# A graph network kernel: the node softmax of layer 1 taken for two pairs of graphs at once, with a third q-k-v slot and new engine sequences

## The chip, the cores and the metric

The kernel runs on all eight cores of one Trainium2 chip. Each core works on its own 16 graphs and never talks to another core. The metric is the device time in microseconds of the slowest core, as a median over executions.

## The reference

There are 128 graphs of 128 nodes with 256 features each. Four residual layers follow each other, each on the rectified layer norm of what the one before left:

```python
h = relu(layernorm(x)); x = x + relu(concat(h, adj @ h / deg) @ W.T)          # layer 0
h = relu(layernorm(x)); q, k = split(h @ W_qk.T); v = h @ W_v.T               # layer 1
w = sum((q @ k.T / 8) * adj, axis=-1); x = x + softmax(w, axis=nodes) * v
h = relu(layernorm(x)); x = x + gcn3(h, adj)                                  # layer 2: three graph convolutions
h = relu(layernorm(x)); x = x + relu(sum_k (T^k h) @ Wk + bk)                 # layer 3: T from attention, k = 0, 1, 2
```

The part that the change touches is the softmax of layer 1: each graph has one logit per node, and the softmax runs over its 128 nodes. So it is one row of 128 numbers for a graph, two rows for a pair of graphs.

## The kernel before

The 16 graphs of a core are eight pairs, j = 0 to 7. Everything of a pair (features, adjacency, its transpose) lies in one tile `given`, with nodes on partitions, and `xs` is the part of it that carries the residual stream. A pair goes through about 30 steps, and the steps of different pairs are interleaved. Each engine runs a list of steps written out by hand as a table of strings: TENSOR (TensorE, with the PSUM bank that a step uses behind the dot), SCALAR (ScalarE), VECTOR (VectorE) and GPSIMD (GpSimd). An entry such as `qkv0/3.2` is the step `qkv0` for pair 3 in bank 2. Engines meet by semaphores alone: `mm` counts what TensorE ended, `hi` the high halves, `read` what was read out of a bank, `got` the rest. A bank is free for its next user when the `read` of the user before has come (`wait_for_bank`). `DEPTH` gives the number of buffers of each kind, and `wait_slot` waits for the reader of the pair that had the buffer before.

Matrix products are made in three matmuls (`product`, L965 to L967) from operands split into a high and a low half: ScalarE copies the high half out of PSUM and VectorE subtracts it for the low half. Products with the plain adjacency (`spread`, L1129, and `adj_k`, L1141) and all transposes are single fp32 matmuls; a plain one shows as two records.

The node softmax of layer 1 takes these steps for every pair:

- TensorE `adj_k` (L1141) multiplies the adjacency with q and k; VectorE `adj_k` (L801) reduces it against q to `logit`, 128 nodes on partitions by 2 graphs.
- TensorE `logit_row` (L1148) transposes `logit` to 2 rows of 128, VectorE `logit_row` (L808) takes their negative maximum, ScalarE `softmax` (L576) the exponential with its sum.
- VectorE `quotient` (L813, L815) divides, TensorE `prob_col` (L1154) transposes back, VectorE `prob_column` (L820) copies the columns out, and `attend` (L825) adds probability times v to the residual.

After `attend`, layer 2 begins: `stats2` and `moments2` on VectorE, `rstd2` on GpSimd, `scale2` (L533) on ScalarE, and `near1` (L1129) on TensorE. At the other end of the kernel, layer 3 has for each pair TensorE `att_rows` (L1163), ScalarE's `att_rows` and `exponent` (L611, L618), VectorE's `alpha` and `row_inv`, ScalarE's `transition` (L623) and TensorE's `trans` (L1185).

At the start, pair 0 is handled in halves: VectorE `split_first` (L658) makes the low half of the aggregate weights, `turn_first` (L733) that of the transposed activations, `first_scale` (L727) the normalised input of the next transpose. FILL puts dummy transposes (L945) where TensorE waits.

## Time and profile before

| | us |
|---|---|
| median of 3 runs | 183.56 |
| lowest and highest run | 182.41, 183.85 |
| profiled execution | 183.48 |
| its span on the slowest core (core 1) | 181.5 |
| its span on the other seven cores | 180.1 to 180.8 |

The page of the profile, from which some rows below are taken, describes one execution on its slowest core. The span runs from the first to the last instruction, and the time of an execution holds about 2 us around it. Busy times are in us. The matmuls of TensorE overlap, so the duration of a record (0.27 us and more) is not what it costs: that is the time from the start of one to the start of the next. L numbers are lines of the kernel before.

### The profile page before, as it was taken

How to read it: one execution, taken by the hardware profiler on the slowest of the kernel's cores; microseconds unless marked ns; L12 is line 12 of the kernel's file. 1: busy time of each engine (PE TensorE's matmuls, PEld its weight loads, DVE VectorE, ACT ScalarE, POOL GpSimd, SP SyncE). 2: the span in 40 equal slices, each digit the busy share in tenths (PEclk: the TensorE clock that was granted, in tenths of full speed). 3: DMA queues.
4: the chain of work that ended last, by engine and by line, in shares of the span. 5: the costliest groups of instructions: out<-in, count | busy, mean ns of one | idle time of the engine just before them, and what ended most of it. 6: DMA issues, size and time to landing. Idle time of an engine off the chain costs nothing.

```text
span 181.5 us, 4277 instructions; the slowest of 8 cores (180.1 to 181.5 us)
## 1 busy us (share of the span) xinstructions
PE 174.6 (96%) x1407; PEld 173.1 (95%) x1407; DVE 141.3 (78%) x479; ACT 118.9 (65%) x282; POOL 89.5 (49%) x162
## 2 busy tenths in 40 slices
PE   6699999999999999999999999999999999999993
PEld 6599998999999999999999999999999999999992
DVE  2597998998989797999995977885656964875563
ACT  3238788668776749578859577696865476478610
POOL 2255878837647448616353207281073208963052
PEclk9969999999999999999999999999999999999999
DMA  6899991000000000000000000000001101003013
GB/s 156 243 290 327 359 240 69 2 4 0 4 2 0 0 4 0 2 4 0 0 2 4 0 4 0 0 4 0 2 4 59 58 4 60 0 4 116 0 58 116
DMA packets 5636, 9.96 MB, mean 55 GB/s; under 512 B 752, under 2 KB 2416, under 8 KB 5616
## 3 DMA queue, kind: packets, MB, share of 16 engines
q1 hardware_dynamic: 5328, 9.31, 16.3%
q10 hardware_dynamic: 288, 0.39, 0.7%
q8 instruction: 11, 0.18, 0.4%
q14 instruction: 9, 0.07, 0.1%
HBM read 7.61 MB, written 2.10 MB: 53 GB/s over the span
## 4 chain that ended last, share of the span: by engine, by line
PE 85%; POOL 4%; DMA 3%; DVE 3%; ACT 1%; issue 1%; ACTq 0%; POOLq 0%; DVEq 0%
PE bank L965 22%; PE bank L966 22%; PE bank L967 22%; PE bank L1129 8%; PE bank L983 5%; DMA qkv_s<-in_packed_dram 3%; PE bank L1141 2%; POOL given L432 1%; POOL rstd L397 1%; PE bank L1185 1%; PE bank L1163 1%; ACT z_s L533 1%; PE bank L945 1%; PE bank L1148 0%; PE bank L1154 0%
## 5 line engine op out<-in xcount | busy, mean ns | idle before, releaser
L391 POOL TENSOR_SCALAR var_eps<-mean_var 128x2 f32<-128x2 f32 x30 | 7.0, 234 | 52.5 <-DVE mean_var L697 51.8
L965 PE MATMUL bank<-w_hop_lo,hT_hi_s 128*128 128x256 f32 (+1 forms) x96 | 27.8, 290 | 0.0
L966 PE MATMUL bank<-w_hop_hi,hT_lo_s 128*128 128x256 f32 (+1 forms) x96 | 27.0, 281 | 0.0
L967 PE MATMUL bank<-w_hop_hi,hT_hi_s 128*128 128x256 f32 (+1 forms) x96 | 27.0, 281 | 0.0
L397 POOL TENSOR_TENSOR rstd<-var_eps,minus_half 128x2 f32<-128x2 f32 x30 | 22.9, 764 | 0.7
L689 DVE BATCH_NORM_STATS2 stats<-given 128x6 f32<-128x256 f32 x60 | 22.1, 410 | 0.5 <-POOL given L432 0.3
L533 ACT ACTIVATE z_s<-given,shift,rstd 128x256 f32<-128x256 f32 x32 | 17.5, 601 | 3.1 <-POOL shift L411 3.1
L965 PEld LDWEIGHTS bank<-w_hop_lo,hT_hi_s 128*128 128x128 f32 x96 | 18.1, 189 | 0.1
L966 PEld LDWEIGHTS bank<-w_hop_hi,hT_lo_s 128*128 128x128 f32 x96 | 18.2, 190 | 0.0
L967 PEld LDWEIGHTS bank<-w_hop_hi,hT_hi_s 128*128 128x128 f32 x96 | 18.1, 188 | 0.0
L454 POOL TENSOR_TENSOR given<-floored_s,given 128x512 f32<-128x512 f32 x7 | 9.0, 1289 | 17.9 <-DVE floored_s L902 17.9
L773 DVE TENSOR_TENSOR near_lo_s<-bank,near_hi_s 128x512 fp32r<-128x512 f32 x16 | 10.8, 683 | 4.6 <-ACT near_hi_s L505 4.6
L983 PE MATMUL bank<-ident,z_s 128*128 128x128 f32 x92 | 13.7, 273 | 0.1
L505 ACT ACTIVATE near_hi_s<-bank 128x512 fp32r<-128x512 f32 x16 | 9.4, 593 | 6.5 <-PE bank L1129 6.5
L432 POOL TENSOR_TENSOR given<-sage_relu_s,given 128x512 f32<-128x512 f32 x8 | 10.3, 1292 | 4.5 <-ACT sage_relu_s L559 4.5
L781 DVE SCALAR_TENSOR_TENSOR hT_lo_s<-bank,hT_hi_s 128x512 fp32r<-128x512 f32 x16 | 10.8, 677 | 2.0 <-ACT hT_hi_s L505 2.0
L505 ACT ACTIVATE hT_hi_s<-bank 128x512 fp32r<-128x512 f32 x16 | 9.6, 597 | 3.1 <-PE bank L983 2.5
L965 PE MATMUL bank<-w_qkv_lo,hT_hi_s 128*128 128x384 f32 x32 | 11.3, 353 | 0.0
L983 PEld LDWEIGHTS bank<-ident,z_s 128*128 128x128 f32 x92 | 10.6, 141 | 0.5 <-issue 0.3
L902 DVE TENSOR_TENSOR floored_s<-bank,minus_bias_diff 128x256 f32<-128x256 f32 x16 | 6.7, 422 | 5.4 <-PE bank L967 5.3
L966 PE MATMUL bank<-w_qkv_hi,hT_lo_s 128*128 128x384 f32 x32 | 10.8, 337 | 0.0
L967 PE MATMUL bank<-w_qkv_hi,hT_hi_s 128*128 128x384 f32 x32 | 10.8, 337 | 0.0
(169 smaller groups left out, 667.1 us busy)
## 6 DMA issues: line engine op xcount, KB each, us to landing
given<-in_packed_dram SPq DMA_DIRECT2D x4, 512.0 KB, 10.2
out_dram<-given SPq DMA_DIRECT2D x7, 256.0 KB, 2.0
z_s<-in_packed_dram SPq DMA_DIRECT2D x4, 256.0 KB, 10.9
given<-in_packed_dram SPq DMA_DIRECT2D x7, 128.0 KB, 6.3
given<-in_packed_dram SPq DMA_DIRECT2D x2, 384.0 KB, 7.8
hid_s<-in_packed_dram SPq DMA_DIRECT2D x2, 256.0 KB, 12.0
floored_s<-in_packed_dram SPq DMA_DIRECT2D x2, 256.0 KB, 10.7
qkv_s<-in_packed_dram SPq DMA_DIRECT2D x1, 384.0 KB, 8.5
```

The costliest lines, as they stand in the source:

```text
L397: nc.gpsimd.tensor_tensor(rstd[l][j][:], var_eps[l][j][:], minus_half[:], ALU.pow).then_inc(got[f"rstd{l}"], 1)
L432: nc.gpsimd.tensor_tensor(xs[j], sage_relu[j][:], xs[j], ALU.add).then_inc(got["x1"], 1)
L505: nc.scalar.activation(halves[j][0][:], view(held or step, j, *dims), func).then_inc(hi[step], 1)
L533: last = nc.scalar.activation(z[l][j][:, g, :], xs[j][:, g, :], func, bias=shift[l][j][:, g:g + 1], scale=factor[:, g:g + 1])
L689: last = nc.vector.bn_stats(stats[l][j][:, g, :], xs[j][:, g, :])
L773: nc.vector.tensor_tensor(l[:], view(held or step, j, *dims), h[:].bitcast(F32), ALU.subtract).then_inc(read[step], 1)
L781: nc.vector.scalar_tensor_tensor(l[:].rearrange("p a b c -> p (a b c)"), view(step, j, 2 * fc * P), 0.0, h[:].bitcast(F32).rearrange("p a ...
L965: nc.tensor.matmul(out_ap, lh, rl, start=start, stop=False, skip_group_check=True)
L966: nc.tensor.matmul(out_ap, ll, rh, start=False, stop=False, skip_group_check=True)
L967: return nc.tensor.matmul(out_ap, lh, rh, start=False, stop=stop, skip_group_check=True)
L983: last = nc.tensor.transpose(v[:, g, c, :], z[l][j][:, g, c * P:(c + 1) * P], ident[:])
L1129: last = nc.tensor.matmul(v[:, c, g, :], h[j][:, g, c * P:(c + 1) * P], adj_t_sb[j][:, g, :], start=True, stop=True)
```

## The change

Pairs are put in groups: 0 and 1 alone, then 2 and 3, 4 and 5, 6 and 7 together. The logits of a group lie side by side, up to four columns, so one `logit_row` transposes up to four rows, one maximum, one exponential and one division serve them, and one `prob_col` transposes them back. The index of `logit_row`, `softmax`, `quotient` and `prob_col` in the tables is now that of the group, 0 to 4. TensorE's `logit_row` waits for the logits of the last pair in the group, and `attend` of either pair waits for the group's columns. `qkv` has three buffers instead of two. The buffer `qk_prod` waits for VectorE's own step two pairs before instead of the transpose. All four tables are new.

```diff
+GROUPS = ((0,), (1,), (2, 3), (4, 5), (6, 7))
+GROUP_OF = {j: k for k, members in enumerate(GROUPS) for j in members}
...
-    "prob": 2, "z0": 2, "hT0": 3, "adjT_split": 8, "sage_y": 3, "sage_relu": 2, "z1": 2, "hT1": 2, "qkv": 2,
+    "prob": 2, "z0": 2, "hT0": 3, "adjT_split": 8, "sage_y": 3, "sage_relu": 2, "z1": 2, "hT1": 2, "qkv": 3,
...
 TENSOR = """
-    turn_first/0.4 turn_first/1.5 node_deg/1.0 sage_y/0.5 self1/0.3 turn0/1.6 self0/0.7 sage0/0 sage1/0 self0/1.5
+    turn_first/0.7 turn_first/1.2 node_deg/1.6 sage_y/0.5 self1/0.6 turn0/1.0 self0/0.1 sage0/0 sage1/0 self1/1.0
...
-        logit = per_pair("logit", [P, 2])
-        minus_max = per_pair("minus_max", [2, 1])
-        prob_sum = per_pair("prob_sum", [2, 1])
-        prob_inv = per_pair("prob_inv", [2, 1])
-        prob_col = per_pair("prob_col", [P, 2])
+        rows = 2 * max(len(members) for members in GROUPS)
+        logit_of_group = per_pair("logit", [P, rows])
+        minus_max = per_pair("minus_max", [rows, 1])
+        prob_sum = per_pair("prob_sum", [rows, 1])
+        prob_inv = per_pair("prob_inv", [rows, 1])
+        prob_col_of_group = per_pair("prob_col", [P, rows])
+
+        def of_pair(whole, j):
+            at = 2 * GROUPS[GROUP_OF[j]].index(j)
+            return whole[GROUP_OF[j]][:, at:at + 2]
+
+        logit = [of_pair(logit_of_group, j) for j in range(pairs)]
+        prob_col = [of_pair(prob_col_of_group, j) for j in range(pairs)]
...
-            def softmax(j):
-                act.wait_ge(got["minus_max"], j + 1)
-                wait_slot(act, "prob", j, mm["prob_col"])
-                if j < DEPTH["prob"]:
+            def softmax(k):
+                act.wait_ge(got["minus_max"], k + 1)
+                wait_slot(act, "prob", k, mm["prob_col"])
+                if k < DEPTH["prob"]:
                     act.wait_ge(const_made, CONSTANTS)
-                nc.scalar.activation(prob[j][0:2, :], view("logit_row", j, P)[0:2, :], ACT.Exp, bias=minus_max[j][:, 0:1],
-                                     accum_out=prob_sum[j][:, 0:1]).then_inc(got["prob"], 1)
+                n = 2 * len(GROUPS[k])
+                nc.scalar.activation(prob[k][0:n, :], view("logit_row", k, P)[0:n, :], ACT.Exp,
+                                     bias=minus_max[k][0:n, 0:1],
+                                     accum_out=prob_sum[k][0:n, 0:1]).then_inc(got["prob"], 1)
...
-                wait_slot(dve, "qk_prod", j, mm["logit_row"])
+                wait_slot(dve, "qk_prod", j, read["adj_k"])
...
-            def logit_row(j):
-                dve.wait_ge(mm["logit_row"], j + 1)
-                nc.vector.reduce_max(minus_max[j][:], view("logit_row", j, P)[0:2, :], AX_X,
+            def logit_row(k):
+                dve.wait_ge(mm["logit_row"], k + 1)
+                n = 2 * len(GROUPS[k])
+                nc.vector.reduce_max(minus_max[k][0:n, :], view("logit_row", k, P)[0:n, :], AX_X,
                                      negate=True).then_inc(got["minus_max"], 1)
 
-            def quotient(j):
-                dve.wait_ge(got["prob"], j + 1)
-                nc.vector.reciprocal(prob_inv[j][:], prob_sum[j][:]).then_inc(got["prob_inv"], 1)
-                dve.wait_ge(got["prob_inv"], j + 1)
-                nc.vector.tensor_scalar(prob[j][0:2, :], prob[j][0:2, :], prob_inv[j][:, 0:1], None,
+            def quotient(k):
+                n = 2 * len(GROUPS[k])
+                dve.wait_ge(got["prob"], k + 1)
+                nc.vector.reciprocal(prob_inv[k][0:n, :], prob_sum[k][0:n, :]).then_inc(got["prob_inv"], 1)
+                dve.wait_ge(got["prob_inv"], k + 1)
+                nc.vector.tensor_scalar(prob[k][0:n, :], prob[k][0:n, :], prob_inv[k][0:n, 0:1], None,
                                         ALU.mult).then_inc(got["prob_norm"], 1)
 
-            def prob_column(j):
-                dve.wait_ge(mm["prob_col"], j + 1)
-                nc.vector.tensor_copy(prob_col[j][:], view("prob_col", j, P)[:, 0:2]).then_inc(read["prob_col"], 1)
+            def prob_column(k):
+                dve.wait_ge(mm["prob_col"], k + 1)
+                n = 2 * len(GROUPS[k])
+                nc.vector.tensor_copy(prob_col_of_group[k][:, 0:n],
+                                      view("prob_col", k, P)[:, 0:n]).then_inc(read["prob_col"], 1)
 
             def attend(j):
-                dve.wait_ge(read["prob_col"], j + 1)
+                dve.wait_ge(read["prob_col"], GROUP_OF[j] + 1)
...
-                free_bank("logit_row", j)
-                pe.wait_ge(read["adj_k"], j + 1)
-                nc.tensor.transpose(view("logit_row", j, P)[0:2, :], logit[j][:], ident[:]).then_inc(mm["logit_row"], 1)
-
-            def prob_column(j):
-                free_bank("prob_col", j)
-                pe.wait_ge(got["prob_norm"], j + 1)
-
-                nc.tensor.transpose(view("prob_col", j, P), prob[j][:], ident[:]).then_inc(mm["prob_col"], 1)
+            def logit_row(k):
+                free_bank("logit_row", k)
+                pe.wait_ge(read["adj_k"], GROUPS[k][-1] + 1)
+                n = 2 * len(GROUPS[k])
+                nc.tensor.transpose(view("logit_row", k, P)[0:n, :], logit_of_group[k][:, 0:n],
+                                    ident[:]).then_inc(mm["logit_row"], 1)
+
+            def prob_column(k):
+                free_bank("prob_col", k)
+                pe.wait_ge(got["prob_norm"], k + 1)
+
+                nc.tensor.transpose(view("prob_col", k, P), prob[k][:], ident[:]).then_inc(mm["prob_col"], 1)
```

What moves in the order is shown at three places. The first is the start of VectorE's sequence, from the split of the aggregate weights on; `hT0_lo_s0` is the low half of the transposed activations of pair 0, `z0_s0` its normalised input. Before:

```order
L658 TENSOR_TENSOR w_agg_lo<-qkv_s1,w_agg_hi 128x256
L733 SCALAR_TENSOR_TENSOR hT0_lo_s0<-bank4,hT0_hi_s0 128x256
L658 TENSOR_TENSOR w_agg_lo<-qkv_s1,w_agg_hi 128x256
L721 TENSOR_TENSOR rstd_deg<-rstd0,deg_floor 128x1
L727 TENSOR_SCALAR z0_s0<-given_0,mean_var0,rstd_deg 128x256
L704 BN_STATS stats0<-given_1 128x6 x2
L709 BN_AGGR mean_var0<-stats0 128x2
L714 TENSOR_SCALAR var_eps0<-mean_var0 128x1
L709 BN_AGGR mean_var0<-stats0 128x2
L733 SCALAR_TENSOR_TENSOR hT0_lo_s0<-bank5,hT0_hi_s0 128x256
```

And now:

```order
L668 TENSOR_TENSOR w_agg_lo<-qkv_s1,w_agg_hi 128x256 x2
L731 TENSOR_TENSOR rstd_deg<-rstd0,deg_floor 128x1
L737 TENSOR_SCALAR z0_s0<-given_0,mean_var0,rstd_deg 128x256
L714 BN_STATS stats0<-given_1 128x6 x2
L719 BN_AGGR mean_var0<-stats0 128x2
L743 SCALAR_TENSOR_TENSOR hT0_lo_s0<-bank7,hT0_hi_s0 128x256
L724 TENSOR_SCALAR var_eps0<-mean_var0 128x1
L719 BN_AGGR mean_var0<-stats0 128x2
L743 SCALAR_TENSOR_TENSOR hT0_lo_s0<-bank2,hT0_hi_s0 128x256
```

The first low half of the activations has moved from between the two splits to behind the statistics of pair 1.

The second place is on TensorE, at `adj_k` of pair 3 (the row that reads `given_3`). Before, the transpose of a softmax that follows is the way back of pair 2, and the twelve products of the aggregate of pair 7 begin:

```order
L1141 MATMUL bank7<-qkv_s1,given_3 128x128 x2
L1154 MATMUL bank4<-ident,prob_s0 128x128
L965 MATMUL bank3<-w_agg_lo,hT0_hi_s1 128x256
L966 MATMUL bank3<-w_agg_hi,hT0_lo_s1 128x256
L967 MATMUL bank3<-w_agg_hi,hT0_hi_s1 128x256
L965 MATMUL bank3<-w_agg_lo,hT0_hi_s1 128x256
```

Now `near1` of pair 0 follows, then the transpose of the logits of pairs 2 and 3, then the self product of pair 7:

```order
L1155 MATMUL bank0<-qkv_s0,given_3 128x128 x2
L1143 MATMUL bank2<-given_0,z2_s0 128x128 x4
L1163 MATMUL bank3<-ident,logit 4x128
L979 MATMUL bank6<-w_self_lo,hT0_hi_s1 128x256
L980 MATMUL bank6<-w_self_hi,hT0_lo_s1 128x256
L981 MATMUL bank6<-w_self_hi,hT0_hi_s1 128x256
```

The logits of pair 3 were transposed 12 products and one transpose behind `adj_k`; now one step of four matmuls (eight records) stands between.

The third place is on ScalarE, from the exponential of pair 2 on. Before:

```order
L576 ACTIVATE prob_s0,prob_sum<-bank6,minus_max 2x128
L559 ACTIVATE sage_relu_s0<-bank0,deg_inv 128x256
L490 ACTIVATE w_hop2_hi<-z3_s0 128x2x256
L581 ACTIVATE hid_s0<-hid_s0 128x512
L551 ACTIVATE sage_y_hi_s1<-bank3,deg_inv 128x256 x2
L533 ACTIVATE z2_s1<-given_1,shift2,rstd2 128x256 x2
```

And now, where the exponential is that of pairs 2 and 3:

```order
L585 ACTIVATE prob_s0,prob_sum<-bank3,minus_max 4x128
L541 ACTIVATE z2_s1<-given_1,shift2,rstd2 128x256 x2
L591 ACTIVATE hid_s0<-hid_s0 128x512
L513 ACTIVATE near1_hi_s0<-bank3 128x512
L567 ACTIVATE sage_relu_s1<-bank0,deg_inv 128x256
L575 ACTIVATE qkv_s1<-bank7 128x384
```

The layer-2 scaling of pair 1 (`z2_s1`) was the fifth instruction behind the exponential; now it is the next one.

## Rows read from the trace of the kernel before

**Rows 1.** The page, part 1: busy us, share, instructions.
```profile
PE 174.6 (96%) x1407; PEld 173.1 (95%) x1407; DVE 141.3 (78%) x479; ACT 118.9 (65%) x282; POOL 89.5 (49%) x162
```
**Rows 2.** The waits of TensorE: engine, line, releaser: us, times, longest.
```profile
PE bank L1001 <- DVE z_s L727: 1.9, 1, 1.9
```
**Rows 3.** Windows of core 1: us, busy (count) of each engine, clock, DMA share, GB/s.
```profile
core 1: us, PE busy (x) PEld busy (x) DVE busy (x) ACT busy (x) POOL busy (x), PEclk, DMA share, GB/s
10.00:15.00 5.00, 5.00 (x34) 5.00 (x34) 4.52 (x20) 2.39 (x7) 3.46 (x8) 0.70 0.96 310
50.00:60.00 10.00, 10.00 (x80) 9.95 (x79) 9.31 (x35) 7.32 (x17) 6.46 (x11) 1.00 0.00 1
```
**Rows 4.** The chain that ended last, 28 to 33 us: start, us, what.
```profile
31.12 0.44 PE bank L983 x4
...
31.67 0.63 PE bank L983 x4
```
**Rows 5.** Timeline of TensorE around a logit transpose: start us, us, line.
```profile
58.80 0.28 PE L967 MATMUL bank<-w_agg_hi,hT_hi_s 128*128 128x256 f32 x1
58.92 0.27 PE L1148 MATMUL bank<-ident,logit 128*2 128x128 f32 x1
58.94 0.42 PE L965 MATMUL bank<-w_qkv_lo,hT_hi_s 128*128 128x384 f32 x1
59.20 0.34 PE L966 MATMUL bank<-w_qkv_hi,hT_lo_s 128*128 128x384 f32 x1
```
**Rows 6.** Timeline of TensorE ahead of the first sage product of pair 0.
```profile
15.11 0.28 PE L967 MATMUL bank<-w_self_hi,hT_hi_s 128*128 128x256 f32 x1
15.48 0.36 PE L965 MATMUL bank<-sage_y_lo_s,adjT_split_hi_s 128*128 128x256 f32 x1
```
**Rows 7.** Timeline at 28 us: VectorE's low half and TensorE behind it.
```profile
27.84 0.86 DVE L791 SCALAR_TENSOR_TENSOR sage_y_lo_s<-bank,deg_inv,sage_y_hi_s 128x256 fp32r<-128x256 f32 x2
...
28.03 0.60 PE L983 MATMUL bank<-ident,z_s 128*128 128x128 f32 x4
...
28.75 0.39 PE L965 MATMUL bank<-w_self_lo,hT_hi_s 128*128 128x256 f32 x1
```
**Rows 8.** The cores: span and mean granted clock.
```profile
core 1: 181.5 us, clock 0.991
core 2: 180.5 us, clock 1.000
```
**Rows 9.** The groups of TensorE: the logit transposes (busy us, mean ns).
```profile
L1148 PE MATMUL bank<-ident,logit 128*2 128x128 f32 x8 | 2.2, 272 | 0.0
```
**Rows 10.** The groups of VectorE and ScalarE in the softmax.
```profile
L815 DVE TENSOR_SCALAR prob_s<-prob_s,prob_inv 2x128 f32<-2x128 f32 x8 | 2.3, 283 | 0.3
L808 DVE TENSOR_REDUCE minus_max<-bank 2x1 f32<-2x128 f32 x8 | 2.2, 273 | 1.9 <-PE bank L1148 1.9
L820 DVE COPY prob_col<-bank 128x2 f32<-128x2 f32 x8 | 1.2, 145 | 0.8 <-PE bank L1154 0.6
L813 DVE RECIPROCAL prob_inv<-prob_sum 2x1 f32<-2x1 f32 x8 | 1.0, 131 | 0.0
...
L576 ACT ACTIVATE prob_s<-bank,minus_max 2x128 f32<-2x128 f32 x8 | 2.7, 343 | 0.0
```
**Rows 11.** Timeline of VectorE at the start: the two weight splits.
```profile
7.60 0.42 DVE L658 TENSOR_TENSOR w_agg_lo<-qkv_s,w_agg_hi 128x256 fp32r<-128x256 f32 x1 [1.23 <-ACT w_agg_hi L494]
...
8.28 0.41 DVE L658 TENSOR_TENSOR w_agg_lo<-qkv_s,w_agg_hi 128x256 fp32r<-128x256 f32 x1
```
**Rows 12.** Timeline at adj_k of pair 3, TensorE and VectorE.
```profile
56.94 0.61 PE L1141 MATMUL bank<-qkv_s,given 128*128 128x128 f32 x4
...
58.12 0.07 DVE L801 DVE_READ_ACCUMULATOR2_ANT logit<- 128x1 f32 x1
```
**Rows 13.** Timeline at the attention rows of pair 5, TensorE and ScalarE.
```profile
159.37 0.38 PE L1163 MATMUL bank<-ident,att_col 128*128 128x128 f32 x2
...
161.85 0.69 ACT L623 ACTIVATE alpha_s<-alpha_s,row_inv 128x128 f32<-128x128 f32 x2
```

More of the change, by code:

```diff
@@ L76 @@
-    scale3/6 diff_z/4 turn3/6 diff_y0/5 att_rows/5 diff_y1/5 exponent/5 scale3/7 transition/5 turn3/7 att_rows/6
-    diff_y0/6 trans/5 exponent/6 diff_y1/6 transition/6 diff_y0/7 diff_z/5 att_rows/7 trans/6 exponent/7 diff_y1/7
-    transition/7 diff_z/6 trans/7 diff_z/7
+    split_first/0 split_first/1 turn_first/0 adj_hi/0 turn_first/1 adj_hi/1 split/1 sage_y/0 adj_hi/2 turn0/1 split/2
+    scale0/2 sage0/0 sage1/0 turn0/2 scale0/3 sage_y/1 turn0/3 adj_hi/3 sage_y/2 scale0/4 sage0/1 sage1/1 sage_y/3
@@ new lines @@
+    turn0/4 sage0/2 sage1/2 adj_hi/4 adj_hi/5 turn1/0 scale0/5 sage1/3 sage0/3 sage_y/4 qkv0/0 qkv1/0 split/3 turn0/5
+    turn1/1 sage0/4 sage_y/5 qkv1/1 sage1/4 softmax/0 split/4 qkv0/1 turn1/2 adj_hi/6 scale0/6 sage0/5 turn0/6
+    scale0/7 turn1/3 softmax/1 split_att/0 adj_hi/7 qkv1/2 sage1/5 qkv0/2 split/5 turn0/7 qkv0/3 sage_y/6 scale2/0
+    sage_y/7 qkv1/3 sage0/6 turn1/4 split/6 near1/0 sage1/6 softmax/2 scale2/1 hid1/0 near1/1 sage0/7 qkv0/4 near2/0
+    split/7 turn1/5 qkv1/4 sage1/7 hid1/1 hid2/0 hid2_hi/0 qkv1/5 split/8 near2/1 scale2/2 supp3/0 near1/2 qkv0/5
@@ L79 @@
+    diff_z/7
 """.split()
 VECTOR = """
[L81 to L84 removed]
@@ L85 @@
-    stats0/3 degree/3 moments0/3 degree_inv/3 turn0/2 stats1/0 degree/4 sage_y/1 moments1/0 stats0/4 stats0/5 scale1/0
-    moments0/4 turn0/3 split/2 degree_inv/4 moments0/5 sage_y/2 turn1/0 degree/5 stats1/1 sage_y/3 degree_inv/5
-    moments1/1 degree/6 stats0/6 moments0/6 scale1/1 turn0/4 degree/7 degree_inv/6 turn0/5 turn1/1 degree_inv/7
-    stats0/7 adj_k/0 stats1/2 sage_y/4 moments1/2 moments0/7 bias/0 scale1/2 logit_row/0 adj_k/1 stats1/3 moments1/3
-    quotient/0 sage_y/5 scale1/3 turn1/2 prob_col/0 logit_row/1 attend/0 stats1/4 turn0/6 quotient/1 split/3 stats2/0
@@ L105 @@
[L105 to L109 removed]
+    first_stats/0 first_moments/0 first_var/0 degree/0 degree_inv/0 first_factor/0 first_scale/0 first_stats/1
@@ new lines @@
+    first_moments/1 first_var/1 split_first/0 split_first/1 first_factor/1 first_scale/1 first_stats/2 first_stats/3
+    first_moments/2 turn_first/0 first_var/2 first_moments/3 turn_first/1 degree_inv/1 first_factor/2 first_var/3
+    first_scale/2 split/1 first_factor/3 stats0/2 first_scale/3 moments0/2 degree/2 sage_y/0 degree_inv/2 turn0/1
+    stats0/3 moments0/3 degree/3 degree_inv/3 split/2 turn0/2 degree/4 stats0/4 degree_inv/4 moments0/4 degree/5
+    sage_y/1 turn0/3 stats1/0 moments1/0 stats0/5 moments0/5 sage_y/2 degree_inv/5 scale1/0 sage_y/3 stats0/6 turn0/4
@@ new lines @@
+    stats1/1 turn1/0 moments1/1 degree/6 moments0/6 stats1/2 stats0/7 sage_y/4 moments1/2 scale1/1 degree/7 moments0/7
+    degree_inv/6 turn0/5 adj_k/0 turn1/1 split/3 stats1/3 degree_inv/7 scale1/2 logit_row/0 sage_y/5 moments1/3
+    quotient/0 bias/0 scale1/3 turn1/2 adj_k/1 logit_row/1 turn0/6 split/4 stats1/4 prob_col/0 turn1/3 attend/0
+    stats2/0 moments1/4 adj_k/2 quotient/1 moments2/0 stats1/5 turn0/7 sage_y/6 prob_col/1 scale1/4 attend/1 stats2/1
+    moments2/1 sage_y/7 adj_k/3 turn1/4 split_att/0 logit_row/2 moments1/5 near1/0 split/5 hid1/0 quotient/2 scale1/5
```

122 lines of the change are left out of this document (54 added, 68 removed).

## The prediction

> **What bounds the kernel now.** I read the page first: TensorE is busy 174.6 of 181.5 us [rows 1]. A busy share alone could hide waiting, so next come the waits of TensorE: the only one behind another engine's result is 1.9 us at the start [rows 2]. In the window from 50 to 60 us TensorE is busy for all ten, and VectorE, the next fullest, for 9.31 [rows 3]. The chain that ended last then gives the pace: four fp32 records of 128 columns take 0.44 us, so 0.11 us each [rows 4]; a 256-column product costs 0.12 us start to start, from 58.80 to 58.92 [rows 5]. So the kernel is a dense stream of matmuls: only removed matmul time, or a removed gap in that stream, shortens it. The gaps I find on TensorE after the first 10 us are small: at 15.11 the next product starts after 0.37 us instead of 0.12, so 0.25 us lost [rows 6]; at 28.03 four transposes of 0.44 us are followed at 28.75, so 0.28 us lost [rows 7]; at 31.67 four transposes take 0.63 instead of 0.44, 0.19 us lost [rows 4]. From there on the steps follow each other at the pitch of their records. Last the cores: 181.5 us for core 1 against 180.5 for core 2, with a clock of 0.991 against 1.000 [rows 8]; the window from 10 to 15 us on core 1 has a granted clock of 0.70 [rows 3].
>
> The sum is made against the profiled execution, 183.48 us, which is its span of 181.5 and 1.98 around it. The median of the runs is 183.56, so 0.1 us above; I treat them as one.
>
> **The change, part by part.**
>
> *Transposes removed.* Eight logit transposes [rows 9] and as many probability transposes, one of each for a pair, become five and five: six records less. What one costs is seen where it stands between products: the logit record starts at 58.92, the next product at 58.94, but the second one only at 59.20, 0.26 later, where a 384-column product takes 0.18 (0.12 times 384/256) [rows 5]; 0.02 + 0.26 - 0.18 is 0.10 us, near the pitch above. The transpose of four rows sends 128 columns as before, and its record is no longer. Six times 0.11 is 0.67 us, all on the engine that bounds: -0.67.
> The Trainium skill, "TensorE: Matmul & The Clock Gate", section "Back-to-back issue gap", has a stream of 128-column matmuls at some 81 ns each; by that the six would be worth 0.49 us, an estimate of that page. The rows with 0.11 us decide here. The same page, section "Seeing it yourself" (its warning on the peak-current limiter), has a die at 13/16 of the clock when three cores run dense matmuls. By that all TensorE work, the removed part too, would cost more; this case's rows disagree, with a clock of 1.000 on core 2.
>
> *VectorE and ScalarE work removed.* Three groups less: a maximum 0.27, a reciprocal 0.13, a scaling 0.28 and a copy 0.14 us on VectorE, 0.83 together, 2.5 us in all; an exponential of 0.34 on ScalarE, 1.0 us in all [rows 10]. Neither engine bounds, and TensorE's stream hides the work: 0. Without that cover it would be 2.5 us, in the stretches where VectorE is at 9.3 of 10.
>
> *Third q-k-v slot and the wait on the product buffer.* No row shows TensorE or ScalarE waiting for an attend that frees a slot. The slot lets pairs 2 and 3 stand together; alone it is worth 0.
>
> *Start of VectorE's sequence.* The second half of the split of the aggregate weights now stands ahead of the low half of the first transposed activations. The first split runs from 7.60 for 0.42 us and the second starts at 8.28 [rows 11]; with nothing between them it can start at about 8.05. So the second z is ready 0.2 us sooner and TensorE's wait of 1.9 shrinks by that. But the moved instruction comes back ahead of the next variance, which feeds pair 1. I take -0.1 of a range from -0.2 to +0.4 (the duration of one such instruction).
>
> *Sage of pair 0.* The low half of sage_y now stands ahead of the degree floor and reciprocal of pair 2 (0.2 and 0.17 us for such instructions). The 0.25 us lost at 15.11 shrinks: -0.2, between 0 and -0.25.
>
> *The two gaps near 28 and 31 us* (0.28 and 0.19) stood where a step took a bank or a z just freed. In the new sequence the transposes of pair 4 come earlier and the first layer-1 transposes later, with more products in between. I count half: -0.2, between 0 and -0.47.
>
> *New close places.* After the k projection of pair 3 the joint logit transpose of pairs 2 and 3 follows with only eight records between, 0.89 us less a switch: about 0.81. What must happen in it is read from the same step before: the four records of the k projection start at 56.94 and end near 57.4, VectorE's second readout of the logits starts at 58.12 and takes 0.07 [rows 12], so 0.8 us, and the hand-over comes on top: +0.1 with a free VectorE. VectorE is the fullest here; a low half of sage_y ahead of it, 0.86 us [rows 7], would add that. I take +0.2, from 0 to 1.0. At the end of the kernel, attention rows to transition: the two transposes start at 159.37 and the last ScalarE step runs from 161.85 for 0.69 us [rows 13], so it ends 3.0 us after TensorE was free for the next step (159.5). Between the two places pair 7 now has 24 products and two transposes, 24 x 0.12 + 0.2 = 3.1 us (36 products, 4.5 us, before), and pair 6 has 27 products and two transposes, 3.4 us, with a ScalarE copy of another pair inside the chain. I take +0.2, from 0 to 0.8.
>
> *The rest of the order.* A stream without gaps can't gain there, only lose: 0, up to +1.7, two such low halves.
>
> Sum: -0.67 - 0.1 - 0.2 - 0.2 + 0.2 + 0.2 = -0.77, so 183.48 - 0.77 = 182.7 us.
>
> **The rivals.**
> *The half-speed stretch goes away: 181.8.* Core 1 is 1.0 us longer than core 2 and has the only window of 0.70. It came right after TensorE had waited 1.9 us. If that wait ends 0.2 sooner and no core falls to the lower level (1.2 GHz), the slowest core is some 0.9 us shorter: 182.7 - 0.9 = 181.8. For it: the lowest run before is 182.41, 1.1 us under the median. Against: the wait hangs on a load that differs from core to core, and eight cores try. By the clock page of the Trainium skill, section "What's actually happening", idleness lowers the clock to half and activity releases it; the trace agrees in that the dip follows the wait, and that 1.7 us still remain speaks against the rival.
> *The early gaps are all won, and nothing is lost later: 181.9.* -0.67 - 0.2 - 0.25 - 0.47 = -1.6. For it: all three gaps have their releaser moved ahead. Against: the new order has its own places like them. With the stretch gone too it would be 181.0.
> *Nothing comes of it: 183.5.* The new close places eat what the transposes give: 0.8 more than I counted; the upper ends of the two close places would do it.
> *Slower: scale 2 of pair 1 stuck behind the joint softmax, 185.3.* In ScalarE's new sequence the layer-2 scaling of pair 1 stands directly behind the exponential of pairs 2 and 3, which waits for the joint transpose, which waits for the k projection of pair 3. From the end of that projection: logits 0.8, transpose 0.3, maximum 0.27, exponential and readout 0.52, scaling 1.2, hand-overs 0.2, together 3.3 us. TensorE has, until it wants the result, eight records (0.9), a transpose (0.1), six products of 256 (0.7) and six of 384 (1.0), and twelve of 256 (1.4): 4.1 us. So it holds by 0.8 us. Each further VectorE instruction ahead of the logits or of the maximum counts in full beyond that. It makes the kernel slower than before from 0.8 + 0.77 = 1.6 us of queueing; with four low halves of 0.86 ahead, 3.4 us, 2.6 reach TensorE and the end is 185.3. Against it: VectorE lost 0.83 us of work here.
>
> **How the numbers follow.** Forecast 182.7: 0.48. Stretch gone or all gaps won (181.0 to 181.9): 0.29. Nothing comes of it (183.5): 0.13. Slower, 185.3: 0.10. About one per cent is what a measurement of this kernel tells from no change: faster is below 181.7, slower above 185.4. Of the 0.29 some 0.22 falls below 181.7, and 0.05 of the forecast: faster 0.27. Of the last case 0.06 lies above 185.4. The rest is 0.67. The range goes from 181.0, the far end of the gains, to 184.6, the forecast with the upper ends of both close places and some of the rest.
>
> **What the profile after would show.** Right: five logit and five probability records of 0.27 us on TensorE; 0.6 to 0.7 us less from the first dense step to the last; the wait for z near 1.7 us; the gap before the first sage product near 0.05 to 0.1. Wrong: a gap of over 0.5 us before the joint logit transpose or the hop transposes of pairs 6 and 7; an idle TensorE row between 45 and 60 us; a ScalarE wait for the maximum with the scaling of pair 1 behind it; a clock other than 1.000 on a core that had it, which would move the time and tell nothing of the change.

## The result: 0.9 per cent less, and more of it on an undisturbed core than in the median

| | before | after |
|---|---|---|
| median of the executions, us | 182.72 (20) | 181.53 (20) |
| lowest, us | 182.20 | 180.60 |
| profiled execution, us | 183.48 | 180.60 |
| its spans on the eight cores, us | 180.1 to 181.5 | 177.9 to 178.7 |
| median span of cores at a clock of 0.997 or more (before: from the runs below) | 180.4 | 178.4 |

The ratio after to before is 0.991, with an interval of 0.989 to 0.993: 1.2 us off the median, where the forecast had 0.8. Executions in which a whole die ran slow (a granted clock down to 0.82), or that lay over 1.5 per cent above the fastest, count in the medians of the times but not in the ratios, in the spans and in the counts of cores. The last line is the one to explain, since a clock that falls on one of eight cores lifts the median and says nothing of the change: an undisturbed core became 2.0 us shorter. In both kernels, nearly half of the executions have a core that runs at half clock for a few microseconds near the start; its span is then some 1.6 us longer, and it usually sets the time.

The profile after, first the page, part 1 (it answers to [rows 1]):

```profile
PE 171.3 (96%) x1401; PEld 169.6 (95%) x1401; DVE 139.9 (78%) x467; ACT 118.3 (66%) x276; POOL 87.4 (49%) x162
```

The six records are gone (1407 to 1401), and TensorE's share is the same 96%. The waits of TensorE (answers to [rows 2]):

```profile
PE bank L1015 <- DVE z_s L737: 2.0, 2, 1.9
...
PE bank L979 <- issue: 0.3, 1, 0.3
PE bank L979 <- DVE sage_y_lo_s L801: 0.2, 1, 0.2
```

The wait for z did not shrink on this core, and two short ones stand on the list that were not there. The prediction called the wait for z the only one behind another engine; there is a second, 1.5 us for GpSimd's identity matrix at the very start, and it is the same in both kernels. The windows of core 1 (answer to [rows 3]) and the cores (answer to [rows 8]):

```profile
10.00:15.00 5.00, 4.51 (x36) 4.08 (x36) 4.93 (x22) 3.25 (x7) 2.73 (x7) 1.00 1.02 305
50.00:60.00 10.00, 10.00 (x86) 9.98 (x85) 9.26 (x29) 6.87 (x17) 6.64 (x13) 1.00 0.00 1
```

```profile
core 1: 178.7 us, clock 1.000
core 2: 178.6 us, clock 1.000
```

Core 1 has a clock of 1.00 from 10 to 15 us, where it had 0.70. That is 1.0 of the 2.9 us between the two profiled executions, and it is chance: the wait ahead of it was 1.9 us in both, and the runs below have such stretches in both kernels. Between 50 and 60 us the stream has no gap in either kernel. The groups of the joint softmax (answers to [rows 9, 10]):

```profile
L585 ACT ACTIVATE prob_s<-bank,minus_max 4x128 f32<-4x128 f32 (+1 forms) x5 | 1.8, 353 | 0.9 <-DVE minus_max L819 0.8
L827 DVE TENSOR_SCALAR prob_s<-prob_s,prob_inv 4x128 f32<-4x128 f32 (+1 forms) x5 | 1.4, 284 | 0.2
L1163 PE MATMUL bank<-ident,logit 128*4 128x128 f32 (+1 forms) x5 | 1.4, 272 | 0.0
...
L819 DVE TENSOR_REDUCE minus_max<-bank 4x1 f32<-4x128 f32 (+1 forms) x5 | 1.4, 270 | 0.7 <-PE bank L1163 0.7
```

Four rows cost what two did: 272 ns against 272 for the transpose, 284 against 283 for the scaling. ScalarE now does wait for the maximum, 0.8 us in all. It waits 0.18 us for pair 0 and 0.61 us for the group of pairs 4 and 5:

```profile
78.60 0.36 ACT L585 ACTIVATE prob_s<-bank,minus_max 4x128 f32<-4x128 f32 x1 [0.61 <-DVE minus_max L819]
```

TensorE has no wait there. At the first new close place, where the prediction feared this wait, there is none (TensorE, then VectorE, then ScalarE):

```profile
54.26 0.60 PE L1155 MATMUL bank<-qkv_s,given 128*128 128x128 f32 x4
54.70 1.06 PE L1143 MATMUL bank<-given,z_s 128*128 128x128 f32 x8
55.59 0.27 PE L1163 MATMUL bank<-ident,logit 128*4 128x128 f32 x1
55.62 0.36 PE L979 MATMUL bank<-w_self_lo,hT_hi_s 128*128 128x256 f32 x1
...
58.84 1.05 PE L1143 MATMUL bank<-given,z_s 128*128 128x128 f32 x8
```

```profile
55.19 0.08 DVE L811 DVE_READ_ACCUMULATOR2_ANT logit<- 128x1 f32 x1
...
55.93 0.27 DVE L819 TENSOR_REDUCE minus_max<-bank 4x1 f32<-4x128 f32 x1
```

```profile
56.64 0.34 ACT L585 ACTIVATE prob_s<-bank,minus_max 4x128 f32<-4x128 f32 x1
...
56.99 1.08 ACT L541 ACTIVATE z_s<-given,shift,rstd 128x256 f32<-128x256 f32 x2
```

The logits of pair 3 are there at 55.27, and TensorE comes to their transpose at 55.59: 0.32 us to spare, no wait. The scaling of pair 1 behind the joint exponential ends at 58.07, and TensorE wants it at 58.84: 0.77 us to spare. The second close place, ScalarE's last step for pair 7 and the transposes behind it:

```profile
168.44 0.70 ACT L633 ACTIVATE alpha_s<-alpha_s,row_inv 128x128 f32<-128x128 f32 x2 [0.60 <-DVE row_inv L907]
```

```profile
169.42 0.38 PE L1201 MATMUL bank<-ident,alpha_s 128*128 128x128 f32 x2
```

It ends at 169.14, 0.28 us before TensorE arrives. For the gaps of [rows 6, 7] the start of TensorE's stream and one later place:

```profile
11.53 0.28 PE L981 MATMUL bank<-w_agg_hi,hT_hi_s 128*128 128x256 f32 x1
12.11 0.35 PE L979 MATMUL bank<-w_self_lo,hT_hi_s 128*128 128x256 f32 x1 [0.30 <-issue]
...
13.98 0.28 PE L981 MATMUL bank<-w_self_hi,hT_hi_s 128*128 128x256 f32 x1
14.45 0.35 PE L979 MATMUL bank<-sage_y_lo_s,adjT_split_hi_s 128*128 128x256 f32 x1 [0.19 <-DVE sage_y_lo_s L801]
...
15.97 0.28 PE L981 MATMUL bank<-w_self_hi,hT_hi_s 128*128 128x256 f32 x1
...
16.32 0.63 PE L997 MATMUL bank<-ident,z_s 128*128 128x128 f32 x4
...
31.52 0.60 PE L997 MATMUL bank<-ident,z_s 128*128 128x128 f32 x4
31.87 0.36 PE L979 MATMUL bank<-w_self_lo,hT_hi_s 128*128 128x256 f32 x1
```

Less the 0.12 us of a product, 0.46 us are lost ahead of the first self product, 0.35 ahead of the first sage product and 0.23 ahead of the transposes of pair 2. At 31.52 four transposes are followed after 0.35 us, as tight as any: in the kernel before it was 0.72 at 28.03 [rows 7]. For the gap of [rows 6] the kernel before has to be read on a core at full clock too, here core 3, where it is 0.75 less 0.12, so 0.63 us:

```profile
13.70 0.28 PE L967 MATMUL bank<-w_self_hi,hT_hi_s 128*128 128x256 f32 x1
14.45 0.35 PE L965 MATMUL bank<-sage_y_lo_s,adjT_split_hi_s 128*128 128x256 f32 x1 [0.47 <-DVE sage_y_lo_s L791]
```

The first loss after is VectorE's. The releaser "issue" names no engine, but the timeline of VectorE has the split of the self weights ending at 12.01, and TensorE starts 0.10 later:

```profile
7.25 0.75 DVE L668 TENSOR_TENSOR w_agg_lo<-qkv_s,w_agg_hi 128x256 fp32r<-128x256 f32 x2
...
9.69 0.39 DVE L743 SCALAR_TENSOR_TENSOR hT_lo_s<-bank,hT_hi_s 128x256 fp32r<-128x256 f32 x1
...
11.33 0.68 DVE L663 TENSOR_TENSOR w_self_lo<-z_s,w_self_hi 128x512 fp32r<-128x512 f32 x1
```

### The profile page after: what moved, and what is told of

It reads as the page before. It is cut to its first block, busy times and chain, and to the rows that moved or that the text cites. A ratio compares the mean times of both kernels' runs of the same rounds, so it can differ in the third digit from the quotient of the medians.

```text
span 178.7 us, 4236 instructions; the slowest of 8 cores (177.9 to 178.7 us)
## 1 busy us (share of the span) xinstructions
PE 171.3 (96%) x1401; PEld 169.6 (95%) x1401; DVE 139.9 (78%) x467; ACT 118.3 (66%) x276; POOL 87.4 (49%) x162
## 4 chain that ended last, share of the span: by engine, by line
PE 89%; DVE 4%; DMA 3%; issue 1%; POOL 1%; SPq 0%; DVEq 0%
PE bank L979 24%; PE bank L981 24%; PE bank L980 24%; PE bank L1143 8%; PE bank L997 6%; DMA given<-in_packed_dram 3%; PE bank L1155 2%; PE bank L1201 1%; PE bank L1179 1%; POOL rstd L426 1%; DVE stats L714 1%; DVE z_s L737 1%; DVE floored_s L916 0%; DVE sage_y_lo_s L801 0%; PE bank L1190 0%
## 5 line engine op out<-in xcount | busy, mean ns | idle before, releaser
L405 POOL TENSOR_TENSOR rstd<-var_eps,minus_half 128x2 f32<-128x2 f32 x30 | 22.0, 732 | 0.7
L440 POOL TENSOR_TENSOR given<-sage_relu_s,given 128x512 f32<-128x512 f32 x8 | 10.3, 1292 | 7.4 <-ACT sage_relu_s L567 7.3
L575 ACT ACTIVATE qkv_s<-bank 128x384 f32<-128x384 f32 x16 | 7.7, 485 | 4.2 <-PE bank L981 4.1
```

The costliest lines, as they stand in the source:

```text
L405: nc.gpsimd.tensor_tensor(rstd[l][j][:], var_eps[l][j][:], minus_half[:], ALU.pow).then_inc(got[f"rstd{l}"], 1)
L440: nc.gpsimd.tensor_tensor(xs[j], sage_relu[j][:], xs[j], ALU.add).then_inc(got["x1"], 1)
```

## The experiments

Each kernel stands beside executions of the kernel before on the same chip. "Undisturbed span" is the median over all cores of its executions with a clock of 0.997 or more; for the kernel before it was 180.3 to 180.4 us on all three chips, so it tells tenths that the time of the slowest core hides. Pitch is the mean time from start to start of the 256-column products that stand between two others, worked out from the records of a profile behind 30 us, the longest left out; with all of them it is 117.9 ns after, 118.4 before and 118.6 at offset 0 (below), so only differences of some tenths between kernels count. "Stream" is the time from the first aggregate product to the last record of TensorE, as a median over the undisturbed cores of a profile: it leaves out the start, where the loads arrive sooner or later by chance, and lies within 0.2 us of the median on most cores. It is 166.7 us before and 165.1 after, 1.65 us less.

**The changed kernel again.** No edit.

> The changed kernel once more, beside the kernel before on the same chip. In the profiled executions TensorE's stream from its first to its last record was 2.05 us shorter, while the medians of the runs differ by 1.2 us. Theory A (the stream is really 2 us shorter on every core, and dips of the clock on one core lift the slowest core's time in many executions of the changed kernel): cores with a clock of 0.999 or more are 1.8 to 2.2 us shorter than those of the kernel before, the slowest core only 1.0 to 1.5. Theory B (part of the 2 us was the chip of that profile): undisturbed cores differ by 1.0 to 1.4 us and the pitch of the 256-column products, 118.7 ns before and 118.05 after in the two profiles, is equal.

Measured: 180.62 against 182.87 us, ratio 0.986 (0.982 to 0.990); undisturbed span 178.3 against 180.4; pitch 117.4 against 118.1 ns. Stream 165.09 us, as in the first profile. Theory A holds for the undisturbed cores, and the pitch is no matter of the chip; its 1.0 to 1.5 us for the slowest core were too low. The median gains 1.2 us in one set and 2.2 in the other, largely by how many executions have a core at half clock (9 of 18 with the change in the first set, 1 of 6 in this one). With such a core the median was 181.83 us in the first set (9 executions), without one 180.97 (9); for the kernel before on this chip it was 184.04 (6) and 182.58 (15).

**The six transposes put back as dummies.**

```diff
-FILL = {("turn_first", 1): 9, ("node_deg", 1): 2, ("sage_y", 0): 2, ("sage0", 0): 0}
+FILL = {("turn_first", 1): 9, ("node_deg", 1): 2, ("sage_y", 0): 2, ("sage0", 0): 0,
+        ("logit_row", 2): 1, ("logit_row", 3): 1, ("logit_row", 4): 1,
+        ("prob_col", 2): 1, ("prob_col", 3): 1, ("prob_col", 4): 1}
```

> The changed kernel with one dummy fp32 transpose of 128 columns ahead of each of the three joint logit and the three joint probability transposes, so the six records that the grouping removed stand again. If a record costs its pitch wherever it stands: 0.6 to 0.7 us longer than the changed kernel (6 x 0.11), on every core. If the removed records had been partly hidden by waits: 0.2 to 0.4. If the grouping saves more than its records (VectorE's and ScalarE's part): this one still shows only 0.67, and the rest must show elsewhere.

Measured: undisturbed span 179.05, so 0.7 us more than with the change (178.3); 182.42 us, ratio 0.996 (0.993 to 0.999). The stream is 165.72 us, 0.63 more. A record costs its pitch: the term of 0.67 stands.

**All the removed work put back, on every engine.** To the dummies came a second maximum, exponential, reciprocal, scaling and readout in each joint group, into a tile of their own.

```diff
+                if k >= 2:
+                    nc.vector.reduce_max(twice[0:n, k - 2, P + 2:P + 3], view("logit_row", k, P)[0:n, :], AX_X, negate=True)
                 nc.vector.reduce_max(minus_max[k][0:n, :], view("logit_row", k, P)[0:n, :], AX_X,
...
```

> The changed kernel with the six dummy transposes and, for each of the three joint groups, a second maximum, exponential, reciprocal, scaling and readout into a scratch buffer: all the work that the grouping removed, on all engines, in the new sequences. The prediction put VectorE's 2.5 us and ScalarE's 1.0 us at nothing. If it is hidden: the span of the kernel with the dummies alone (179.1 us on undisturbed cores, against 178.4), within 0.1 us. If VectorE's load reaches TensorE: 0.3 to 2.5 us longer, with gaps between 40 and 110 us.

Measured: undisturbed span 179.0, with the dummies alone 179.05 on another chip; the streams are 165.71 and 165.72 us. VectorE's and ScalarE's work is hidden entirely; ratio to before 0.994 (0.991 to 0.996).

**The third slot alone,** in the kernel before.

```diff
-    ..., "qkv": 2,
+    ..., "qkv": 3,
```

> The kernel before with three q-k-v buffers instead of two and nothing else: the slot alone. The prediction had 0 for it. What is open: in the profiles the 256-column products of the kernel before start 118.1 ns apart, those of every kernel with the change 117.4, which over the whole stream is some 0.9 us that no term of the prediction holds. Theory A (the pitch depends on where the buffers lie, and the third slot moves those behind it): the pitch falls towards 117.4 and undisturbed cores are 0.5 to 0.9 us under the 180.4 us of the kernel before. Theory B (it depends on the order of the work): pitch 118.1, span within 0.1 us of 180.4.

Measured: undisturbed span 180.25 against 180.3, pitch 118.1, stream 166.66 against 166.74, ratio 1.002 (0.999 to 1.005). The slot is worth nothing by itself, and the third slot's shift of the buffers behind it does not set the pitch.

**Grouping in the old order.** Groups of pairs 2 and 3, and of 4 and 5, in the sequences of the kernel before, with three q-k-v slots; the layer-2 scaling of pair 4 goes three steps back on ScalarE, and the attends and statistics of pairs 2 and 4 stand by those of 3 and 5.

```diff
-GROUPS = ((0,), (1,), (2, 3), (4, 5), (6, 7))
+GROUPS = ((0,), (1,), (2, 3), (4, 5), (6,), (7,))
```

> Grouping without a new order: the sequences of the kernel before, with one softmax for pairs 2 and 3 and one for 4 and 5 at the place of the later pair, pairs 6 and 7 alone, three q-k-v slots. Four transposes less. If the records alone count: 4 x 0.11 = 0.44 us less than the kernel before. If the sequences have to be made for it: the attend of pair 4 comes late for its first layer-2 spread, with 15 records (1.8 us) to hide 3.5 us of VectorE, GpSimd and ScalarE work, so a gap of 1 to 2 us there and a time 0.5 to 1.5 us above the kernel before. The pitch of the products beside it: 117.4 if the buffers' places set it, 118.1 if the order does.

Measured: 190.44 us, ratio 1.040 (1.035 to 1.045), 6.9 us more than before. The groups of TensorE show where:

```profile
L1144 PE MATMUL bank<-given,z_s 128*128 128x128 f32 x64 | 9.5, 296 | 4.9 <-issue 4.9
```

TensorE stands 3.9 us ahead of the spread of pair 4 and 1.0 ahead of that of pair 2. The releaser is not named, but ScalarE's scaling of pair 4 comes late by as much, behind four attends in a row on VectorE and then GpSimd:

```profile
95.07 1.09 ACT L542 ACTIVATE z_s<-given,shift,rstd 128x256 f32<-128x256 f32 x2 [3.72 <-POOL shift L420]
```

The lower clock follows, and each of the 48 cores of the six executions has a mean of 0.963 to 0.991 (windows of core 5: us, length, busy and count of each engine, clock, DMA share, GB/s):

```profile
70.00:100.00 30.00, 25.05 (x191) 24.63 (x190) 21.72 (x69) 18.32 (x39) 15.98 (x30) 0.92 0.00 1
100.00:130.00 30.00, 30.00 (x249) 29.99 (x248) 22.61 (x72) 21.91 (x52) 10.40 (x20) 0.96 0.00 1
```

The expectation of 1 to 2 us of gap was too low by half or more, it had none ahead of pair 2, and it left the clock out. Four transposes are worth 0.44 us; what makes the group pay is an order that keeps other work between it and its readers. One thing did not fit with the old order: the pitch was 117.5.

**One unused tile of 128 bytes in the kernel before.**

```diff
         row_inv = per_pair("row_inv", [P, 2])
+        sb("gap", [P, 32])
```

> The kernel before with one unused tile of 128 bytes a partition allocated ahead of the z buffers, nothing else. In the change the logit and probability columns of a pair grow from two to four values, which moves every activation buffer behind them (z, hT, adjT_split, sage_y, near, support, diff) up by 128 bytes a partition, from offset 224 to offset 96 in a block of 256; the weights stay. The kernel with three slots alone moved near and diff by 3072 bytes, a multiple of 256, and kept a pitch of 118.1 ns; the grouping in the old order had 117.5. Theory A (the place of the activation buffers sets the pitch): with this tile alone the pitch of the 256-column products falls from 118.1 to 117.4 ns, gaps stay as they are, and undisturbed cores end 0.7 to 1.0 us under the kernel before (180.35). Theory B (something else in the changed code sets it): pitch 118.1, span 180.2 to 180.5.

Measured: pitch 117.5 ns, undisturbed span 179.9 against 180.35, stream 166.28 against 166.74, ratio 0.997 (0.994 to 1.001). Theory A, though with 0.45 us instead of 0.7 to 1.0. On TensorE the transposes of alpha show it, for the same order of work (core 2, count, shortest, median and longest duration, first and last start). The kernel before:

```profile
L1148 PE MATMUL bank<-ident,logit x8: 270/270/273, 35.0 to 104.3; 128*2 128x128 f32 x8
...
L1185 PE MATMUL bank<-ident,alpha_s x16: 270/272/274, 109.3 to 170.6; 128*128 128x128 f32 x16
```

and with the tile:

```profile
L1149 PE MATMUL bank<-ident,logit x8: 270/272/273, 35.1 to 104.1; 128*2 128x128 f32 x8
...
L1186 PE MATMUL bank<-ident,alpha_s x16: 271/273/274, 109.0 to 170.2; 128*128 128x128 f32 x16
```

From the first logit transpose to the last of alpha 135.6 us become 135.1.

**The same tile in the changed kernel,** which takes its buffers back to where they were.

> The changed kernel with the same unused tile of 128 bytes, which brings its activation buffers back to offset 224 as in the kernel before. Theory A (place of the buffers): the pitch rises to 118.1 ns and undisturbed cores take 0.7 to 1.0 us more than 178.4. Theory B: 117.4 and 178.3 to 178.5.

Measured: pitch 118.1, undisturbed span 179.1, 0.7 us more than 178.4 (on another chip); stream 165.69 us, 0.60 more; ratio to before 0.994 (0.990 to 0.998). The same stretch takes 132.4 us in the changed kernel, run again:

```profile
L1163 PE MATMUL bank<-ident,logit x5: 270/272/273, 36.5 to 89.6; 128*4 128x128 f32 x3, 128*2 128x128 f32 x2
...
L1201 PE MATMUL bank<-ident,alpha_s x16: 270/272/274, 106.3 to 168.9; 128*128 128x128 f32 x16
```

and 133.1 with the tile:

```profile
L1164 PE MATMUL bank<-ident,logit x5: 270/272/273, 36.7 to 90.1; 128*4 128x128 f32 x3, 128*2 128x128 f32 x2
...
L1202 PE MATMUL bank<-ident,alpha_s x16: 270/272/273, 106.9 to 169.8; 128*128 128x128 f32 x16
```

So a part of the gain, 0.46 to 0.60 us, is a side effect: two small tiles grew by 64 bytes each and moved the buffers behind them.

**The start of VectorE undone,** with the matching swap on ScalarE.

```diff
-    first_moments/1 first_var/1 split_first/0 split_first/1 first_factor/1 first_scale/1 ...
+    first_moments/1 first_var/1 split_first/0 turn_first/0 split_first/1 first_factor/1 first_scale/1 ...
```

> The changed kernel with the start of VectorE's and ScalarE's sequences as before: first split, low half of the first activations, second split. The prediction had +0.1 us for this (from -0.4 to +0.2). By the traces: the second z comes some 0.3 us later, and the new wait of 0.44 us ahead of the first self product shrinks or goes, since the split of the self weights stands behind less. Theory A (one gain taken back by the other): within 0.15 us of the changed kernel. Theory B (z alone counts): 0.3 us longer. Theory C (the new wait outweighs): 0.1 to 0.2 us shorter.

Measured: undisturbed span 178.4 against 178.3, 182.11 us, ratio 0.993 (0.989 to 0.998). Theory A has the number, within 0.1 us. Its reason fits on five of the seven undisturbed cores: the loss ahead of the first self product is 0.32 to 0.35 us there, where seven of eight with the change have 0.43 to 0.46, and the stream is 164.94 us, 0.15 less. On the other two it is 0.50 and 0.58. That the second z comes later in exchange can't be told from the arrival of the loads. Core 3:

```profile
11.21 0.27 PE L981 MATMUL bank<-w_agg_hi,hT_hi_s 128*128 128x256 f32 x1
11.65 0.35 PE L979 MATMUL bank<-w_self_lo,hT_hi_s 128*128 128x256 f32 x1 [0.17 <-issue]
```

Its profile also has the lower clock in the making, on core 2. TensorE is idle for 2.2 of the 3.5 us up to 10.3, and then (us, length, busy and count, clock, DMA share, GB/s):

```profile
6.80:10.30 3.50, 1.26 (x10) 1.00 0.98 317
10.30:14.00 3.70, 3.70 (x21) 0.54 1.01 314
```

The granted clock is 1.00 in the idle stretch and 0.54 behind it, which is mostly the level of 1.2 GHz: 21 records in 3.7 us, where core 1 above has 36 in 5.0. By the Trainium skill, "TensorE: Matmul & The Clock Gate", section "What's actually happening", a clock gate halves TensorE's clock after idleness, and activity lifts it again. The trace agrees in that the stretch at 0.54 follows the idle one.

**The order at sage undone.**

```diff
-    ... degree/2 sage_y/0 degree_inv/2 ...
+    ... degree/2 degree_inv/2 sage_y/0 ...
```

> The changed kernel with the degree floor and reciprocal of pair 2 back ahead of the low half of sage_y of pair 0. The prediction priced the move at -0.2 us. If that holds: the gap ahead of the first sage product grows from 0.35 us to 0.55 to 0.65, and undisturbed cores end 0.2 to 0.3 us later. If a later wait on the same engine (0.23 us ahead of the transposes of pair 2) takes the difference up: under 0.1 us longer.

Measured: undisturbed span 178.4, on another chip than the changed kernel's 178.3 and 178.4; ratio 0.991 (0.988 to 0.995). The timeline of core 0:

```profile
13.78 0.28 PE L981 MATMUL bank<-w_self_hi,hT_hi_s 128*128 128x256 f32 x1
14.64 0.35 PE L979 MATMUL bank<-sage_y_lo_s,adjT_split_hi_s 128*128 128x256 f32 x1 [0.58 <-DVE sage_y_lo_s L801]
...
16.02 0.28 PE L981 MATMUL bank<-w_self_hi,hT_hi_s 128*128 128x256 f32 x1
16.14 0.61 PE L997 MATMUL bank<-ident,z_s 128*128 128x128 f32 x4
```

The first gap grows by 0.39 us (0.86 against 0.47) and the one ahead of the transposes of pair 2 goes (0.12 against 0.35). From the first self product to those transposes it is 4.23 us (from 11.91) against 4.21 with the change (12.11 to 16.32). VectorE makes both inputs; what one wins the other loses. The stream has 165.09 us in both.

**A longer fill:** 17 dummies ahead of the second z in place of 9.

> The changed kernel with 17 instead of 9 dummy transposes ahead of the wait for the second z: 8 x 0.11 = 0.88 us more of dense records in a wait that lasted 1.07 us on the quickest core and 2.0 on the slowest. Theory A (the half-speed stretch follows TensorE's idle time): undisturbed cores keep their span within 0.1 us, the granted clock stays at 1.00 on nearly all cores, and the median of the slowest core falls by 0.5 to 0.9 us. Theory B (the stretch has nothing to do with the idle time): as many cores with a clock under 0.995 as in the changed kernel, time within 0.2 us. Theory C (the load comes sooner than the dummies end): up to 0.3 us longer.

Measured: 180.80 us, 180.62 to 181.05, ratio 0.986 (0.982 to 0.990); undisturbed span 178.55, 0.2 more. No core of 48 had a stretch of the lower clock. Theory A on the clock, but not on the median, which is 0.2 us longer instead of 0.5 to 0.9 shorter: the changed kernel beside it had only 2 such cores of 48, so there was little to win.

**Buffers at offset 0, with the longer fill,** by a tile of 160 bytes.

```diff
+        sb("gap", [P, 40])
```

> The changed kernel with an unused tile of 160 bytes, so that the activation buffers start at offset 0 of a block of 256, and with 17 dummy transposes ahead of the second z as in the longer fill. If the pitch depends on how many blocks a read touches, it is at its best here: under 117.4 ns, span up to 0.8 us under 178.6. If only offset 224 was bad and others are alike: pitch 117.4, span 178.5 to 178.7. The fill: with 48 cores more, none or one at the lower clock for a stretch, where the kernels with 9 dummies had about one core in ten, so the median of the slowest core stays within 0.6 us above the median span.

Measured: pitch 118.25 ns, undisturbed span 179.3, stream 165.90 (165.09 with the longer fill alone), 182.15 us, ratio 0.994 (0.990 to 0.998). Both theories fall: offset 96 is the good place of the three tried, and 0 is no better than 224. Two cores of 72 had a short stretch.

**The start reordered against both waits,** in the kernel of the last experiment.

```diff
-    turn_first/0.7 turn_first/1.2 node_deg/1.6 sage_y/0.5 self1/0.6 turn0/1.0 self0/0.1 sage0/0 sage1/0 self1/1.0
+    turn_first/0.7 turn_first/1.2 node_deg/1.6 sage_y/0.5 self1/0.6 self0/0.1 turn0/1.0 sage0/0 sage1/0 self1/1.0
...
-    ... degree_inv/1 first_factor/2 first_var/3 first_scale/2 split/1 first_factor/3 stats0/2 first_scale/3 moments0/2 degree/2 sage_y/0 degree_inv/2
+    ... degree_inv/1 first_var/3 split/1 first_factor/2 first_scale/2 first_factor/3 stats0/2 first_scale/3 moments0/2 sage_y/0 degree/2 degree_inv/2
```

> The same as the aligned one with the longer fill, and the start reordered against the two waits of VectorE's making: TensorE does the self product of the second graph of pair 0 ahead of the transposes of pair 1; VectorE splits the self weights ahead of the third and fourth scaling, and makes the low half of sage_y ahead of the degree sum of pair 2. If VectorE's order was the cause of the waits: 0.44 us ahead of the first self product falls to under 0.1, the one ahead of the first sage product stays at 0.3 to 0.5, and undisturbed cores end 0.2 to 0.5 us earlier. If VectorE's total work up to there is the bound: the waits only move, within 0.1 us.

Measured: undisturbed span 179.7, 0.4 more than the kernel that it was made from (179.3); 182.17 us, ratio 0.998 (0.994 to 1.001); stream 166.16 against 165.90. The wait ahead of the first self product goes on four of the seven undisturbed cores, the one ahead of the first sage product grows, and a new one comes ahead of the self product of pair 1 (waits of TensorE, core 3):

```profile
PE bank L980 <- DVE sage_y_lo_s L802: 0.6, 1, 0.6
PE bank L980 <- DVE hT_lo_s L751: 0.4, 1, 0.4
```

Neither theory has it: the waits move, as they would if VectorE's total work were the bound, but their sum grows, so the order counts too, and this one is worse. No version tried beats the changed kernel.

## Why the prediction was right, and where its steps were not

The direction and the main mechanism (a removed record in a dense stream) came out, and 0.9 per cent is on the forecast's side of one per cent, if barely: the second set of executions has 1.4. The time was 1.2 us below the forecast and inside the range. That says little by itself: the forecast of 182.7 started from 183.48, and the kernel before had 182.72 beside the changed one, so a change worth nothing would have met it. What counts is the difference, 0.8 forecast and 1.2 measured. On an undisturbed core the sum was -0.77 and the runs have -2.0, so that the size came near in the median is partly luck: the half clock on single cores hid what the terms lacked. Term by term:

- **Six transposes, -0.67.** Right: 0.63 in the stream and 0.7 in the span by the dummies. The 0.49 by the Trainium skill, "TensorE: Matmul & The Clock Gate", section "Back-to-back issue gap", is too low here; the rows decide.
- **VectorE's and ScalarE's removed work, 0; third slot, 0.** Right: 179.0 against 179.05, 180.25 against 180.3.
- **Start of VectorE, -0.1, and sage of pair 0, -0.2.** Undoing the first costs 0.1 us of span, which is the term but also the limit of what these runs can tell; the second is worth nothing. The gap at sage did shrink, from 0.63 us on undisturbed cores to 0.35, where the prediction had 0.05 to 0.1 left. The 0.25 of [rows 6] was read on core 1, the one at the lower clock, where TensorE is late by itself and the gap looks small. What was missed is who waits next on the same engine: the split of the self weights (0.46 lost) and the transposes of pair 2 (0.23). The prediction named one follower, the variance of pair 1, and it was not the one that mattered.
- **The gaps near 28 and 31 us, -0.2.** Too small: both are gone, 0.34 and 0.26 us by the records of all undisturbed cores, so -0.6. Their releasers had been moved well ahead, and taking half was caution without a reason. No experiment put these gaps back; the size is read from the records of the two kernels.
- **New close places, +0.2 and +0.2.** Both 0. The first holds by 0.32 us and the second by 0.28; the logits took 1.0 us from the start of the k projection, where [rows 12] had 1.25, and ScalarE's chain for pair 7 fits. The lower end of both ranges was the value.
- **Missing: the place of the buffers, -0.45 to -0.7.** No term had it, and no row of before could show it; the diff could, by two tiles that doubled.

In the stream the transposes are -0.63, the two gaps -0.6 and the buffers some -0.55. The losses at its start are 1.04 us (0.46, 0.35 and 0.23) where the kernel before had 0.63 on most cores, so +0.4. That makes -1.4 of the 1.65 us measured, where the prediction would have seen 0.6 to 0.7 from the first dense step to the last; 0.3 us stay open. The rest of the 2.0 us lies ahead of the stream and can't be told from chance: from TensorE's first record to its first aggregate record it is 8.0 to 8.8 us, from one profile to the next, by when the loads arrive.

Of the rivals, "all early gaps won, nothing lost later" came nearest: its gaps did go, its 181.9 is near the median of 181.53, but not by its own sum: the gaps at the start were not won, and the buffers made up for them. "The half-speed stretch goes away" is not what happened: it is absent in the profiled execution and in half of the others, and nearly as often in the kernel before. Counted over all runs but the grouping in the old order (cores of the two kernels and of every variant), a clock under 0.9935 stands on 115 of 1320 cores with 9 dummies and on 3 of 216 with 17. The slower case was priced well: its margin of 0.8 us is 0.77 in the profile. The grouping in the old order shows a related case with no margin, where the group's own layer-2 scaling comes late: 6.9 us.

## What to carry to other kernels

In a dense stream of matmuls a removed record is worth its pitch and a removed VectorE instruction nothing, but a group that waits for its last member needs some microseconds of other work before its readers, or it costs more than ten times what it saves. When an instruction on a full engine is moved ahead for one reader, look for the next reader on that engine before counting the gain. Read gaps on a core at full clock, and compare layouts as well as orders: a tile that grows moves everything behind it.

## What the hardware showed that was not expected

The pitch of the 256-column products depends on where in a partition the activation buffers lie: 117.4 to 117.5 ns at offset 96 in a block of 256 bytes, 118.1 at 224 and 118.25 at 0, with the weights at 128 throughout. The offsets are counted from the order of allocation in the kernel; what the runs show are the shifts by 128, 160 and 3072 bytes. That is 0.5 to 0.6 per cent, or 0.46 to 0.60 us of the stream (0.8 us from 96 to 0), and it followed the tile in both kernels and both orders. Why is open: the distance to the weights, or something in how the rows are read, and three places are too few to say.

The lower clock is drawn per core and per execution. A wait of 1.9 us was followed by it on core 1 before (0.70 from 10 to 15 us) and not on core 1 after (1.00); over all runs it came on 115 of 1320 cores. Covering 0.9 us of the wait with dummies made it rare, 3 of 216, with an undisturbed span 0.2 us longer. Behind the idle 3.9 us of the grouping in the old order it came on all 48.
